# The last two steps of the last FFN: down product in plain fp32 with tokens on rows

## The edit

The sum of batch 1 over all steps but the last two gets its bias and is turned as before, but by a matmul against the identity that adds it to banks 0 and 2, tokens on rows. The last two steps (32 and 33) go down in plain fp32, `hh` as the stationary operand, straight to those banks. For step 33 the router matmul comes ahead of gate and up, and SiLU, gating and weighting work in halves of 256 columns. The turned sum of batch 0 comes ahead of step 31's down product. Batch 1 is stored in two halves.

```diff
@@ -47,6 +47,8 @@
 NSTEP = len(STEPS)
 ONSET = {b: min(k for k in range(NSTEP) if STEPS[k][1] == b) for b in range(B)}
 LAST = {b: max(k for k in range(NSTEP) if STEPS[k][1] == b) for b in range(B)}
+PLAIN = 2
+FOLDED = NSTEP - PLAIN
 GW = 3 * P + P
 REC = GW + 2
 EPS = 1e-5
@@ -302,6 +304,10 @@
         SLOT_BANKS = (5, 1)
         ROW_BANKS = (4, 0)
 
+        def by_token(i):
+
+            return bank[:, 2 * i // TB * 2, i * P:(i + 1) * P]
+
         def second_bank(e):
             return 4 if e < E0 - 1 else 0
 
@@ -351,10 +357,10 @@
             for n in range(3, PAIRS):
                 sp.wait_ge(Z["split_ready"], n - 2)
                 sp.dma_start(rec[:, n % 3, :], rec_d[n]).then_inc(Z["rec_ready%d" % (n % 3)], 16)
-            for b in range(B):
-                sp.wait_ge(Z["out_ready"], b + 1)
-                sp.dma_start(out_d[:, b * TB:(b + 1) * TB], out[:, b * TB:(b + 1) * TB]).then_inc(Z["stored"], 16)
-            sp.wait_ge(Z["stored"], 16 * B)
+            for n, (t0, t1) in enumerate(((0, TB), (TB, TB + 2), (TB + 2, T))):
+                sp.wait_ge(Z["out_ready"], n + 1)
+                sp.dma_start(out_d[:, t0:t1], out[:, t0:t1]).then_inc(Z["stored"], 16)
+            sp.wait_ge(Z["stored"], 16 * 3)
 
 
         @block.gpsimd
@@ -954,16 +960,40 @@
             gated(7)
             low_hidden(6)
             weighted(7)
-            for k in range(8, NSTEP):
+            def last_gated(h):
+
+                k, cs = NSTEP - 1, slice(h * S // 2, (h + 1) * S // 2)
+                dve.wait_ge(Z["sil_ready"], k + 1 + h)
+                dve.wait_ge(Z["up_psum"], k + 1)
+                dve.scalar_tensor_tensor(gu[:, k % 2, cs], bank[:, 2 + k % 2, cs], bias[:, STEPS[k][0] % SPLITS, 1:2],
+                                         sil[:, k % 2, cs], ALU.add, ALU.mult).then_inc(Z["gu_ready"], 1)
+
+            def last_weighted(h):
+
+                k, cs = NSTEP - 1, slice(h * S // 2, (h + 1) * S // 2)
+                n = sum(u > 0 for u, _ in STEPS)
+                dve.wait_ge(Z["upw_psum"], n)
+                dve.wait_ge(Z["gu_ready"], n + h)
+                dve.tensor_tensor(hh[:, k % 2, cs], gu[:, k % 2, cs], bank[:, 5 - k % 2, cs], ALU.mult)\
+                    .then_inc(Z["hh_ready"], 1)
+
+            def added(n, t0, t1, src):
+
+                dve.wait_ge(Z["outT_psum"], n)
+                dve.tensor_tensor(out[:, t0:t1, :].rearrange("p t d -> p (t d)"), src,
+                                  x3[:, t0:t1, :].rearrange("p t d -> p (t d)"), ALU.add).then_inc(Z["out_ready"], 1)
+
+            for k in range(8, NSTEP - 1):
                 gated(k)
-                low_hidden(k - 1)
+                if k <= FOLDED:
+                    low_hidden(k - 1)
                 weighted(k)
-            low_hidden(NSTEP - 1)
-            for b in range(B):
-                dve.wait_ge(Z["outT_psum"], b + 1)
-                dve.tensor_tensor(out[:, b * TB:(b + 1) * TB, :].rearrange("p t d -> p (t d)"), bank[:, 6 + b, :],
-                                  x3[:, b * TB:(b + 1) * TB, :].rearrange("p t d -> p (t d)"), ALU.add)\
-                    .then_inc(Z["out_ready"], 1)
+            for h in range(2):
+                last_gated(h)
+                last_weighted(h)
+            added(1, 0, TB, bank[:, 6, :])
+            for h in range(2):
+                added(2 + h, TB + 2 * h, TB + 2 * h + 2, bank[:, 2 * h, h * S // 2:(h + 1) * S // 2])
 
 
         @block.scalar
@@ -1246,6 +1276,15 @@
                 act.activation(sil[:, k % 2, :], bank[:, k % 2, :], f, bias=bias[:, STEPS[k][0] % SPLITS, 0:1])\
                     .then_inc(Z["sil_ready"], 1)
 
+            def silu_half(k, h):
+
+                if h == 0:
+                    act.wait_ge(Z["hh_ready"], k - 1)
+                    act.wait_ge(Z["gate_psum"], k + 1)
+                cs = slice(h * S // 2, (h + 1) * S // 2)
+                act.activation(sil[:, k % 2, cs], bank[:, k % 2, cs], ACT.Silu, bias=bias[:, STEPS[k][0] % SPLITS, 0:1])\
+                    .then_inc(Z["sil_ready"], 1)
+
             def high_hidden(k):
                 act.wait_ge(Z["hh_ready"], k + 1)
                 if k >= 2:
@@ -1253,7 +1292,7 @@
                 act.copy(hhi[:, k % 2, :], hh[:, k % 2, :]).then_inc(Z["hhi_ready"], 1)
 
             def result(b):
-                act.wait_ge(Z["down_done"], LAST[b] + 1)
+                act.wait_ge(Z["down_done"], min(LAST[b], FOLDED - 1) + 1)
                 act.activation(yT[:, b * S:(b + 1) * S], bank[:, 6 + b, :], ACT.Identity, bias=const("bd_s"))\
                     .then_inc(Z["yT_ready"], 1)
 
@@ -1294,11 +1333,13 @@
             high_hidden(5)
             silu(7)
             high_hidden(6)
-            for k in range(8, NSTEP):
+            for k in range(8, NSTEP - 1):
                 silu(k)
-                high_hidden(k - 1)
+                if k <= FOLDED:
+                    high_hidden(k - 1)
             result(0)
-            high_hidden(NSTEP - 1)
+            for h in range(2):
+                silu_half(NSTEP - 1, h)
             result(1)
 
 
@@ -1979,8 +2020,8 @@
                 pe.matmul(d, whi[:, r, w], hhi[:, k % 2, :], start=(k == ONSET[b]), stop=False, skip_group_check=True)
                 pe.matmul(d, wlo[:, r, w], hhi[:, k % 2, :], start=False, stop=False, skip_group_check=True)
                 pe.wait_ge(Z["hlo_ready"], k + 1)
-                pe.matmul(d, whi[:, r, w], hlo[:, k % 2, :], start=False, stop=(k == LAST[b]), skip_group_check=True)\
-                    .then_inc(Z["down_done"], 1)
+                pe.matmul(d, whi[:, r, w], hlo[:, k % 2, :], start=False, stop=(k == min(LAST[b], FOLDED - 1)),
+                          skip_group_check=True).then_inc(Z["down_done"], 1)
 
             def result_turned(b):
                 pe.wait_ge(Z["yT_ready"], b + 1)
@@ -1988,6 +2029,26 @@
                     c = (b * TB + i) * P
                     ins = turn(bank[:, 6 + b, i * P:(i + 1) * P], yT[:, c:c + P])
                 ins.then_inc(Z["outT_psum"], 1)
+
+            def plain_down(k, first):
+
+                u = STEPS[k][0]
+                for i in range(TB):
+                    if first:
+                        pe.wait_ge(Z["hh_ready"], k + 1)
+                    else:
+                        pe.wait_ge(Z["hh_ready"], k + 1 + 2 * i // TB)
+                    ins = pe.matmul(by_token(i), hh[:, k % 2, i * P:(i + 1) * P], rec[:, u % 3, 2 * P:3 * P],
+                                    start=(first and i % 2 == 0), stop=not first, skip_group_check=True)
+                    if not first and i % 2:
+                        ins.then_inc(Z["outT_psum"], 1)
+
+            def folded_turned():
+
+                pe.wait_ge(Z["yT_ready"], B)
+                for i in range(TB):
+                    c = (TB + i) * P
+                    pe.matmul(by_token(i), yT[:, c:c + P], ident, start=False, stop=False, skip_group_check=True)
 
             turned_back(0)
             cross_scores(0)
@@ -2036,13 +2097,18 @@
             router_weights(7)
             down(5)
             for k in range(8, NSTEP):
+                if k == NSTEP - 1:
+                    pe.wait_ge(Z["hh_ready"], k - 1)
+                    router_weights(k)
                 gate_and_up(k)
-                router_weights(k)
+                if k == NSTEP - 1:
+                    result_turned(0)
+                else:
+                    router_weights(k)
                 down(k - 2)
-            down(NSTEP - 2)
-            result_turned(0)
-            down(NSTEP - 1)
-            result_turned(1)
+            plain_down(FOLDED, True)
+            folded_turned()
+            plain_down(FOLDED + 1, False)
 
 
 def constants():
```

## What the kernel has to compute

```python
shared = dot(silu(dot(x, Wg_s) + bg_s) * (dot(x, Wu_s) + bu_s), Wd_s) + bd_s
gate = silu(einsum('th,ehi->eti', x, Wg) + bg[:, None, :])
up = einsum('th,ehi->eti', x, Wu) + bu[:, None, :]
down = einsum('eti,eih->eth', gate * up, Wd) + bd[:, None, :]
routed = einsum('te,eth->th', w_full, down)
return (shared + routed).reshape(b, s, h)
```

## Baseline

| | us |
|---|---|
| median of 3 runs | 242.89 |
| lowest and highest run | 242.58, 243.04 |
| span of the profiled execution | 241.0 |
| TensorE busy in that span | 223.5 (93%) |
| VectorE busy | 174.1 (72%) |
| ScalarE busy | 130.0 (54%) |
| GpSimd busy | 80.1 (33%) |

### Profiler output for the unedited kernel

One profiled execution on the slowest core, in us unless ns is written; L12 is line 12 of the kernel. 1 busy time (PEld: TensorE's weight loads), 2 busy tenths in 40 slices (PEclk: granted clock), 3 DMA queues, 4 the chain that ended last, 5 costly groups with the idle time before them and its releaser, 6 DMA issues.

```text
span 241.0 us, 3705 instructions
## 1 busy us (share of the span) xinstructions
PE 223.5 (93%) x1220; PEld 155.8 (65%) x1228; DVE 174.1 (72%) x428; ACT 130.0 (54%) x266; POOL 80.1 (33%) x118
## 2 busy tenths in 40 slices
PE   8979998999997888999999998988999999999993
PEld 2446544755564344678688976755888888888861
DVE  2689765763376887797361688888888889888883
ACT  2436557678536921452544767885455455554551
POOL 6245996020430600000491202242543453353000
PEclk9999999999999999999999999999999999999997
DMA  6327649100000000000052000000112212200002
GB/s 233 118 53 214 246 104 383 65 0 0 3 0 0 1 0 4 0 3 0 1 135 86 0 3 1 0 0 0 46 44 61 70 48 55 77 0 0 3 0 87
DMA packets 6152, 12.92 MB, mean 54 GB/s; under 512 B 1139, under 2 KB 2259, under 8 KB 5878
## 3 DMA queue, kind: packets, MB, share of 16 engines
q1 hardware_dynamic: 5302, 11.91, 15.5%
q10 hardware_dynamic: 832, 0.78, 1.0%
HBM read 10.78 MB, written 0.52 MB: 47 GB/s over the span
## 4 chain that ended last, share of the span: by engine, by line
PE 75%; DVE 15%; ACT 6%; issue 3%; POOL 1%; DVEq 0%; another core or an unknown queue 0%; ACTq 0%; POOLq 0%
PE bank L1945 6%; PE bank L1949 6%; PE bank L1946 6%; PE bank L1308 6%; PE bank L1448 5%; PE bank L1434 5%; DVE att L712 4%; PE bank L1389 4%; PE bank L1795 3%; PE bank L1982 3%; PE bank L1979 3%; PE bank L1334 3%; PE bank L1782 3%; PE bank L1980 3%; PE bank L1960 3%
## 5 line engine op out<-in xcount | busy, mean ns | idle before, releaser
L1246 ACT ACTIVATE arena_d<-bank,bias 128x512 f32<-128x512 f32 x34 | 23.4, 687 | 30.4 <-PE bank L1949 30.4
L898 DVE SCALAR_TENSOR_TENSOR arena_d<-bank,bias,arena_d 128x512 f32<-128x512 f32 x34 | 25.4, 750 | 9.7 <-ACT arena_d L1246 9.7
L577 DVE TENSOR_REDUCE smax<-bank 128x3 f32<-128x462 f32 (+2 forms) x44 | 25.2, 618 | 8.4 <-PE bank L1389 8.4
L1058 ACT ACTIVATE arena_c<-bank 128x512 f32<-128x512 f32 x40 | 22.6, 598 | 10.2 <-PE bank L1448 5.4
L1945 PE MATMUL bank<-arena_b 128*128 128x512 f32 x68 | 27.0, 397 | 0.4 <-DVE arena_d L909 0.4
L1949 PE MATMUL bank<-arena_b 128*128 128x512 f32 x68 | 26.7, 392 | 0.0
L1946 PE MATMUL bank<-arena_b 128*128 128x512 f32 x68 | 26.5, 390 | 0.0
L472 POOL CAST arena_b<-rec 128x512 fp32r<-128x512 f32 x17 | 13.2, 776 | 28.4 <-PE bank L1982 28.3
L1253 ACT CAST arena_a<-arena_d 128x512 fp32r<-128x512 f32 x34 | 20.8, 612 | 2.7 <-DVE arena_d L909 2.5
L909 DVE TENSOR_TENSOR arena_d<-arena_d,bank 128x512 f32<-128x512 f32 x32 | 21.8, 680 | 0.7 <-PE bank L1960 0.3
L916 DVE TENSOR_TENSOR arena_a<-arena_d,arena_a 128x512 fp32r<-128x512 f32 x30 | 21.5, 716 | 0.8 <-ACT arena_a L1253 0.7
(11 more groups left out here) (257 smaller groups left out, 482.6 us busy)
## 6 DMA issues: line engine op xcount, KB each, us to landing
rec<-in_rec SPq DMA_DIRECT2D x17, 257.0 KB, 2.6
arena_d<-in_fc SPq DMA_DIRECT2D x1, 2048.0 KB, 9.2
fc<-in_fc SPq DMA_DIRECT2D x1, 2048.0 KB, 7.9
arena_a<-yhi SPq DMA_DIRECT2D x14, 64.0 KB, 2.0
x<-in_x SPq DMA_DIRECT2D x2, 256.0 KB, 4.2
out<-x SPq DMA_DIRECT2D x2, 256.0 KB, 2.0
arena_a<-ylo SPq DMA_DIRECT2D x7, 64.0 KB, 2.0
pack<-in_pack ACTq DMA_DIRECT2D x1, 382.0 KB, 5.4
```

The source lines that it names most:

```text
L577: dve.tensor_reduce(dst, src, AX.X, ALU.max).then_inc(Z["max_done"], 1)
L898: dve.scalar_tensor_tensor(to[:, k % 2, :], bank[:, 2 + k % 2, :], bias[:, u % SPLITS, 1:2], sil[:, k % 2, :], ALU.add, ALU.mult).then_inc ...
L1058: act.activation(pT[:, n % RING, :], bank[:, 3 + n % 2, :], ACT.Exp, scale=float(DH) ** -0.5)\
L1246: act.activation(sil[:, k % 2, :], bank[:, k % 2, :], f, bias=bias[:, STEPS[k][0] % SPLITS, 0:1])\
```

## Forecast, written ahead of the run

A dependency tail, not a busy engine, was the bound; with TensorE's branch ending last, two half adds end near 236.4 instead of 238.58, saving about 2.2 us, perhaps another tenth from the store: 240.6 us, range 239.9 to 241.5.

## On the chip

Change in run time: -0.75%.

| | before | after |
|---|---|---|
| median, us | 242.76 (4 runs) | 240.93 (4 runs) |
| lowest and highest run, us | 242.58, 243.04 | 240.81, 241.45 |
| span of the profiled execution, us | 241.0 | 239.6 |
| TensorE busy in the span, us | 223.5 | 223.8 |

The ratio is 0.9925, 95% interval 0.9913 to 0.9936: 1.83 us faster, with an interval of about 1.5 to 2.1 us. The 242.76 us of the kernel before hold a fourth run beside the three whose median is 242.89. The profiled execution after is the longest of its four runs, so the tails are compared from one common event, the end of step 30's down product, and not from the two spans.

What follows compares the result with a forecast made beforehand.

Steps and rivals of the forecast that it cites:

- The tail is a chain of dependencies: Kernel end after the last gate matmul at 231.49: waits alternate engines; taking split, bias and transposes off saves about 2.2 us.
- The VectorE branch: Last step after gate and up end near 232.6: four half-width operations of about 0.42 us end near 234.4.
- The bias of batch 1 ends near 234.5: TensorE branch of the tail: after the down matmuls near 233.8, the bias takes 0.69 us and ends near 234.5.
- Sixteen fp32 128x128 matmuls: TensorE branch of the tail: four transposes, four folds, eight plain products at about 0.14 us each (8.6 us for 64).
- The four transposes of batch 0 and three down matmuls end near 233.8: Start of the TensorE branch: this work, after 232.4, was to end near 233.8.
- the first two products of step 33 near 235.6: End of the TensorE branch: folds end near 235.1, then the first two plain products are out near 235.6.
- The smaller last store may give a tenth: Very end of the kernel: the last store, half as large, may give another tenth beyond about 2.2 us.
- A store lands 2.46 us after its issue: End of the kernel before: the store was read as landing 2.46 us after its issue.
- three stores that wait for one another: Strongest way to slower, at the stores: 235.1 plus three times 2.46 ends at 242.5, time 244.4 us; slower 0.04.

## Afterwards

### Why the prediction was right, and where it was short

The kernel became 1.83 us faster (ratio 0.9925, 0.9913 to 0.9936), because the last step no longer ends in a relay between engines. Before, SiLU, gating, weighting, the split of the hidden tile, three matmuls, bias, four transposes and an add followed one another, and TensorE worked 5.60 us of the 7.55 us between step 30's down product (its end) and the end of the last add. After, it works 5.59 us of 6.05 us. That is 1.5 us: 1.24 us of it came also with the last add left whole (6.31 us), and halving that add gave the other 0.27 us. The last store, half as large, accounts for the remaining 0.3 us. The run medians give the same order: 1.1 us for the relay and 0.7 us for the finer end, the add and the store in halves. Two further parts of the change, the router matmul ahead of gate and up for step 33 and the earlier turning of batch 0, were in every run that had the plain products, so what each is worth is not shown.

- *The tail is a chain of dependencies, and taking the last step's split, bias and transposes off it is the gain.* Right. With everything of the change but a whole add and a whole store at the end, the kernel was still 1.1 us faster than before (ratio 0.9953, 0.9941 to 0.9965). With the add and the store in halves alone, in the old arithmetic, it was 0.46 us faster.
- *The VectorE branch is not needed before TensorE's.* Right, although the branch was longer than forecast. Four half operations were put at 0.42 us each, to end near 234.4; counted from the end of step 30's down product (231.03 before, 231.42 after, so 0.39 us come off), they ended near 234.7, as the gatings took 0.48 us and each weighting waited for its gating. TensorE loads the tile 0.8 us later (235.84 against 235.07). With SiLU, gating and weighting in full width the time was 241.13 us (ratio 0.9931, 0.9919 to 0.9944), with the change's 0.9925 within its interval, and the last add ended as many us after step 30's down product, 6.04.
- *The bias of batch 1 ends near 234.5, and work of TensorE hides it.* Right but for 0.16 us: it ended at 234.9, or 234.5 after taking off the 0.39 us by which the later trace is shifted. What hides it is the plain product of step 32. The hiding just fails to be whole: the first fold's weight load starts at 234.95, and the four folds take 1.05 us where four such products in a row take 0.89. With step 32 split as before, TensorE stood 0.77 us for the bias, and 0.8 us of the gain were lost.
- *Sixteen fp32 128x128 matmuls (four transposes, four products against the identity, here called folds, and eight plain products) count about 0.14 us each.* This is the step that failed. The 0.14 us were 8.6 us divided by 64 records of the first expert layer; but its loops issue 8 x 4 = 32 products, and each leaves two records. A plain fp32 product in a row of others takes TensorE 0.89 / 4 = 0.22 us; only a transpose, one record, takes 0.11 us (0.44 us for four). So step 32's four products took 0.89 us instead of 0.56, the folds 1.05 us instead of 0.55 (0.16 us of that lost at the first, where TensorE is held for the turned sum), and the folds ended 1.2 us after the bias (234.90 to 236.11) instead of the 0.6 forecast. The last add ended 0.7 us later than forecast (237.1 on the old trace's count, instead of 236.4). With transposes in the folds' place (the earlier steps' sum left out of batch 1's output) the kernel was 240.47 us, 2.4 us faster than before: about the missing half microsecond, and by its trace the last add ended 0.49 us sooner.
- *The four transposes of batch 0 and three down matmuls end near 233.8, the first two products of step 33 near 235.6.* The first came true in part by luck: four transposes at 0.14 us and three down matmuls at 0.23 us, 1.25 us, reach the forecast 233.8 from gate and up's end at 232.6, not from the 232.4 that it names; the products did end at 233.8 (234.18 less 0.39), as the transposes were cheaper than counted. The second left two products 0.5 us behind the folds, where 0.14 us each makes 0.28; they took 0.46.
- *The smaller last store may give a tenth.* Mis-sized the other way. From the last add to the end of the span it went from 2.42 to 2.14 us, 0.28 us, and with 256 KB stored at the end of the changed kernel it was 2.47 us again. From issue to landing it is 2.0 us for 256 KB and 1.7 us for 128 KB. "DMA: Bandwidth & Descriptors" of the Trainium skill, "Anatomy of one DMA", gives a fixed cost of about 2.0 us and bytes over 436e9 a second for a DMA that GpSimd issues; by that page 128 KB less are an estimated 0.30 us, and the traces agree on this difference. On the whole time they don't: by that page 256 KB are an estimated 2.6 us, and these stores, issued by the sync engine, took 2.0.
- *A store lands 2.46 us after its issue; three stores that wait for one another would make the kernel 1.5 us slower.* The reading was wrong, though the forecast sum did not use it. The 2.46 us reach from the issue of the first of two stores to the end of the second's issuing; each landed 2.0 us after its own issue. Three times 2.0 us from the forecast 235.1 is 241.1, about where the span before ended, so that even then the kernel would hardly have been slower. Nor did the stores wait: after, the first was issued at 235.70 and took 2.0 us, the second was issued once its half add had ended at 237.02, ahead of that landing, and the two of 128 KB landed 1.7 us after their issue.

The two size errors partly cancel: 0.7 us too little for TensorE's work, 0.2 us too little for what the store saves. The forecast of 2.3 us less those 0.5 us is the 1.8 us measured, and 240.93 us lies in the range of 239.9 to 241.5 us. That the errors went opposite ways was luck; that the relay was the cause was not.

The prices of the parts can't simply be added. Finer adds and stores gave 0.46 us in the old tail and 0.7 us in the new, where the first half add also runs beside the second half of the products; the intervals of the two (0.24 to 0.68 us, and about 0.3 to 1.1 us) overlap, so that this difference is not settled. How much of it is the add and how much the store was read from traces only: the last add ended 0.15 us sooner in the old tail and 0.27 us in the new, and from there to the end of the span it took 0.13 us less (2.42 to 2.29) and 0.33 us less (2.47 to 2.14).

### What to carry to other kernels

Where the last steps hand one tile from engine to engine, do only the newest step's work behind it, finish the older sum earlier, and let other matmuls cover its bias; here TensorE then lost 0.16 us on its way to the last product, while with the last step but one left in the old arithmetic it waited 0.77 us for that bias. Once TensorE is what the tail waits for, halving the operations that feed it bought nothing here, and the tail is priced by its matmuls: a transpose expressed as a plain fp32 product with the identity took twice a true transpose (0.22 against 0.11 us). What it buys, the sum in the same bank, would otherwise want a further add; that alternative was not run. Before using a group's busy time as a price, divide it by the matmuls that the program issues, not by the records of the trace, and hold it against a stretch where they run in a row. And read a store's time from its landing, not from the length of a merged timeline row.

### What the runs showed of the hardware that was not expected

A plain fp32 product of 128x128 with 128 moving columns is two matmul records and two weight loads, 0.89 us for four in a row; a transpose of the same size is one of each, 0.44 us for four. "Perfetto Trace Analysis" of the Trainium skill, section "Transposes", asks that logical transposes use the transpose and not a standard matmul; the run with transposes in place of the products against the identity agrees, by 0.51 us on the chain for four (0.54 against 1.05 us). "FP8 and Floating Point Precision" of the Trainium skill, "TensorE Precision Notes", counts four passes for true fp32; at 2.4 GHz and 128 columns that is an estimated 0.21 us, and the 0.22 us measured here at a granted clock of 1.00 agree.
